# One S block per chunk prepared in the first layer of a four-layer graph network, with row sums shared by GpSimd

## Chip, core and metric

The kernel runs on one core of a Trainium2 chip. The metric is the device time of one execution in microseconds; it is 1621.63 us in the median of 3 runs (1618.66 to 1622.49).

## What is computed

Four layers over N = 4096 nodes with 128 features and a 4096 x 4096 matrix `adj` in fp32. After each layer x is replaced by layernorm(x + layer(x)).

```python
# layer 0
A = a * adj; A[i, i] += 1 - a
x = relu(((A / A.sum(axis=1, keepdims=True)) @ x) @ W.T + b)
# layer 1
msg = relu((adj @ x) @ W_msg.T + b_msg);  x = gru_cell(msg, x, ...)
# layer 2: attention with 4 heads over adj.T, exp(max(0.2 * C, C)), weights times adj again
# layer 3
h = z @ W + B
mask = (adj < 0.5) & ~eye
r = where(mask, adj, 1.0)
S = where(mask, exp(-(1 / r - 1 / mu) ** 2 / (2 * sigma ** 2)), 0.0)
out = S @ h
```

S depends on `adj` alone, so any of its blocks can be computed in an earlier layer that has the same block of `adj` in on-chip memory.

## The kernel before

Every layer walks the matrix in 8 chunks of 512 output nodes (CH), each chunk in 8 blocks of four 128 x 512 tiles. A block is 1 MB, 128 x 2048 in fp32. SP loads blocks into a ring of four slots; block b always lies in slot b % 4, and a load waits for the users of the block that lay there before. TensorE multiplies a block (`products`, L421, or `l3_block`, L678) in four fp32 matmuls, which the trace shows as eight records. The order on every engine is written out by hand, and semaphores (`wait_ge`, `then_inc`) order the engines among each other; each engine runs its own list in order.

Layer 0. TensorE accumulates a chunk in PSUM bank 0. VectorE also needs the row sums of the matrix: it copies block 0 to `rowacc` (L1134), adds the seven others (L1137), folds 2048 columns to 1024 and 512 (L1147, L1148), and TensorE makes the degree from that (`l0_degree`, L429). ScalarE takes the finished accumulator (`l0_take`, L738). The rest of chunk c - 1 (`l0_mix`, `l0_project`, `l0_residual`, `l0_finish`, `l0_transpose`) is done between the blocks of chunk c. The degree matmuls stand ahead of block 0 of the next chunk, which itself waits for the take. GpSimd has no work in this layer.

Layer 3 needs a block of S for each block of `adj`: `cut` (VectorE, adj where it is below 0.5), a seed of 1 / r (ScalarE, Ln and Exp, L972 and L974), `refine` (VectorE, one Newton step, L1398 and L1399), `sense` (ScalarE, Square and Exp, L980 and L982). Blocks 1, 3, 5 and 7 of each chunk (STORED) are prepared in layer 1, while they lie in the ring (`kept_cut`, `kept_seed`, `kept_refine`, `kept_sense`, `kept_store`), go to device memory (`s_dram`) and are loaded again in layer 3 (`load_s`). Blocks 0, 2, 4 and 6 (FRESH) are computed in layer 3 itself from fresh loads of `adj` (`load_r`). ScalarE's order there for each fresh block m is seed(m + 1), sense(m), with the take of the last chunk's sum behind the first sense of a chunk and three small rstd steps in the last but one. VectorE's is refine(m), cut(m + 2), with the residual and the finish of the last chunk behind the last two refines. For chunk 0 the order of blocks is 1, 3, 5, 0, 2, 4, 6, 7, and the end of layer 2 (`l2_transpose`, `l2_project`, `l2_keep_h`) stands between them.

Of the kernel before, what the change touches and what calls it, by code (L numbers as in the profile page):

```python
# [12 lines left out]
P = 128  # L13
# [3 lines left out]
CH = 512  # L17
# [24 lines left out]
FRESH = (0, 2, 4, 6)  # L42
STORED = (1, 3, 5, 7)
# [11 lines left out]
def block_order(c):  # L55

    return STORED[:3] + FRESH + STORED[3:] if c == 0 else tuple(range(NBLK))

# [39 lines left out]
def gnn_layers_kernel(nc, adjT, adj, x_nat, x_T, wpack, cpack, rpack, out):  # L98
# [5 lines left out]
    with ctx:  # L104
# [3 lines left out]
        def sem(name):  # L108
            return ctx.enter_context(nc.semaphore(name))
# [9 lines left out]
        rowacc = work[:, 0:BW]  # L119
# [59 lines left out]
        bank = [ps[:, i, :] for i in range(8)]  # L179

# [12 lines left out]
        def acc(c):  # L193

            return bank[0] if c % 2 else bank[7]
# [36 lines left out]
        kp_in = [sem(f"kept_loaded_{j}") for j in range(KEPT)]  # L232
# [15 lines left out]
        s_sel = sem("selections")  # L248

# [11 lines left out]
        def _(sp):  # L261
# [13 lines left out]
            def layer0(c, b):  # L275
                sp.wait_ge(l0_mult, c * NBLK + (b - RING + 1))
                sp.wait_ge(l0_sum, c * NBLK + (b - RING + 1))
                load(adjT, c, b)

            for b in range(RING, NBLK):  # L280
                layer0(0, b)
                if b == RING + 1:
                    sp.dma_start(xt[:, 0:2 * CH], x_T[:, 0:2 * CH]).then_inc(s_xt, 16)
            with sp.Fori(1, NCH) as c:
                for b in range(NBLK):
                    layer0(c, b)


            for b in range(RING):
                sp.wait_ge(l0_mult, NCH * NBLK - RING + b + 1)  # L290
                sp.wait_ge(l0_sum, NCH * NBLK - RING + b + 1)
                load(adjT, 0, b)
# [40 lines left out]
            for j in range(KEPT):  # L333
                sp.wait_ge(kp_out[j], 16 * NCH)
            sp.wait_ge(l2_mult, NCH * NT - 2)
            load_s(0, 1)
            load_s(0, 5)
            sp.wait_ge(l2_mult, NCH * NT)
            for b in STORED:
                if b not in (1, 5):  # L340
                    load_s(0, b)
                if b == 3:
                    load_r(RING - 1)
# [27 lines left out]


# [25 lines left out]
        def _(pe):  # L398
# [46 lines left out]
            def l0_chunk(c, tail, first_tail=False):  # L445
                for b in range(NBLK):
                    if tail and b == 0:
                        l0_degree(c - 1)
# [10 lines left out]
                    if tail and b == 4:  # L459
                        l0_transpose(c - 1, first_tail)  # L460
# [46 lines left out]
            def l1_chunk(c, tail, first=False, first_tail=False):  # L507
                for b in range(NBLK):
                    if first and b == 0:
                        l0_degree(NCH - 1)  # L510
                        pe.wait_ge(l0_norm, NCH - 1)
                    if first and b == NBLK - 1:
                        pe.wait_ge(l0_norm, NCH)
                    block_loaded(pe, 1, c, b)
                    products(acc(c), xb, b, l1_mult)
                    if first and b == 0:
                        l0_project(NCH - 1)
                    if first and b == 3:
                        l0_transpose(NCH - 1, False)
# [164 lines left out]
            l3_block(0, 1)  # L684
            l2_tail_numerators(NCH - 1)
            l3_block(0, 3)
            l3_block(0, 5)
            l3_block(0, 0)
            l2_transpose(NCH - 1)
            l3_block(0, 2)  # L690
            l2_project(NCH - 1)
            for b in block_order(0)[5:-1]:
                l3_block(0, b)
            pe.wait_ge(l2_h, NCH)
            l3_block(0, block_order(0)[-1])
# [8 lines left out]
        def _(act):  # L704
# [4 lines left out]
            act.preload_act_table_set(LN_EXP)  # L709
            act.wait_ge(s_bc_ps, 1)  # L710
# [23 lines left out]
            def l0_take(c, first=False):  # L734
# [3 lines left out]
                fn(agg[:, :], bank[0], ACT.Copy, scale=bc[:, R_AL:R_AL + 1]).then_inc(l0_acc_taken, 1)  # L738
# [5 lines left out]
            l0_take(0, first=True)  # L744
            rstd_seed(0, l0_var, l0_seed)
            l0_keep_xt(0)
            with act.Fori(1, NCH - 1) as c:
                o.enter(c, 1, 1)
                l0_take(c)
                rstd_seed(c, l0_var, l0_seed)  # L750
                l0_keep_xt(c)
            o.leave(NCH - 2)
# [92 lines left out]
            rstd_seed(NCH - 1, l0_var, l0_seed)  # L845
# [5 lines left out]
            kept_sense(0, 1)  # L851
            kept_seed(0, 3, fresh=True)
# [165 lines left out]
        def _(dve):  # L1018
# [81 lines left out]
            def l0_mix(c):  # L1100
                dve.wait_ge(l0_acc_taken, c + 1)
                v.scalar_tensor_tensor(out=agg2[:, :], in0=xt[:, chunk(c)], scalar=oma, in1=agg[:, :],
                                       op0=ALU.mult, op1=ALU.add).then_inc(l0_mixed, 1)

            def l0_residual(c):
# [3 lines left out]
                then(v.tensor_scalar(d0, bank[2][:, 0:TPC], bc[:, R_AL:R_AL + 1], oma, ALU.mult, ALU.add))  # L1109
                then(v.scalar_tensor_tensor(out=d1, in0=d0, scalar=0.0, in1=d0, op0=ALU.is_equal, op1=ALU.add))  # L1110
                then(v.reciprocal(d2, d1))
                then(v.scalar_tensor_tensor(out=d3, in0=d0, scalar=0.0, in1=d2, op0=ALU.not_equal, op1=ALU.mult))
                dve.wait_ge(l0_proj, c + 1)
                for t in range(TPC):
                    step(v.scalar_tensor_tensor(out=t0[:, t * P:(t + 1) * P], in0=bank[1][:, t * P:(t + 1) * P],
# [3 lines left out]
                then(v.scalar_tensor_tensor(out=pre[:, :], in0=t0[:, :], scalar=0.0, in1=xa[:, chunk(c)],  # L1119
                                            op0=ALU.max, op1=ALU.add))  # L1120
                variance(pre, l0_var)

            def l0_finish(c, first=False):
                rstd(l0_seed, c)
                normalise(pre, l0_norm, xb[:, chunk(c)])

            def l0_chunk(c, tail, first_tail=False):
                for b in range(NBLK):
                    block_loaded(dve, 0, c, b)
                    src = ring[:, b % RING, :, :].rearrange("p t q -> p (t q)")  # L1130
                    if b == 0:
                        if tail:
                            dve.wait_ge(l0_fold, c)
                        v.tensor_copy(rowacc, src).then_inc(l0_sum, 1)  # L1134
                    else:
                        dve.wait_ge(l0_sum, c * NBLK + b)
                        v.tensor_tensor(rowacc, rowacc, src, ALU.add).then_inc(l0_sum, 1)  # L1137
                    if not tail and b == RING + 1:
                        setup()
                    if tail and b == 0:  # L1140
                        l0_mix(c - 1)
                    if tail and b == 1:
                        l0_residual(c - 1)
                    if tail and b == 3:
                        l0_finish(c - 1, first_tail)
                dve.wait_ge(l0_sum, (c + 1) * NBLK)
                then(v.tensor_tensor(rowacc[:, 0:2 * CH], rowacc[:, 0:2 * CH], rowacc[:, 2 * CH:4 * CH], ALU.add))  # L1147
                v.tensor_tensor(rows[:, :], rowacc[:, 0:CH], rowacc[:, CH:2 * CH], ALU.add).then_inc(l0_fold, 1)  # L1148

            l0_chunk(0, tail=False)  # L1150
            dve.wait_ge(s_xt, 16)
            for i in range(RING):
                dve.wait_ge(s_xa[i], 16)
            l0_chunk(1, tail=True, first_tail=True)
            dve.wait_ge(s_xt_rest, 16)
            with dve.Fori(2, NCH) as c:
                o.enter(c, 2, PER_L0)
                l0_chunk(c, tail=True)
# [331 lines left out]
```

## Time and profile before

| what | value |
| --- | --- |
| median of 3 runs | 1621.63 us |
| profiled execution, time / span | 1621.5 us / 1619.5 us |
| TensorE busy (PE) | 1514.2 us, 94% |
| VectorE busy (DVE) | 1476.6 us, 91% |
| ScalarE busy (ACT) | 1011.0 us, 62% |
| GpSimd busy (POOL) | 780.9 us, 48% |
| read from / written to device memory | 273.37 MB / 35.65 MB |

Layer 0 ends near 253 us, layer 1 near 586, layer 2 near 1332. PE in the rows is the matmul engine and PEld its weight loads, which overlap it; SPq and ACTq are the DMA issues of those queues. In a timeline the columns are start, duration, engine, line, operation, output and inputs, shape, count, and in brackets the idle time ahead with what ended it. The duration of a matmul record includes the end of the pipeline, so starts are the better measure of pace.

### The profile page before, as it was taken

Reading aid. Unit: us, or ns where it says so; the run is one execution under the profiler, and the core shown is the slowest. Engines: PE = TensorE matmul, PEld = TensorE weight load, DVE = VectorE, ACT = ScalarE, POOL = GpSimd, SP = SyncE. Lnnn points to the kernel's source line nnn. Section 1 sums busy time; section 2 is a strip of 40 time slices with the busy share of each in tenths; the row PEclk is TensorE's granted clock in tenths of the full one; section 3 lists DMA queues with packets and bytes.
Section 4 is the critical chain, followed back from the end, with each engine's and each line's share of the span. In section 5 each row is a group of like instructions: output and inputs, shape, how many; then the busy total and the mean of one; then the engine's idle time right before and its main releaser. Section 6 shows DMA issues by size and latency. Waiting matters only on the chain.

```text
span 1619.5 us, 23691 instructions
## 1 busy us (share of the span) xinstructions
PE 1514.2 (94%) x8438; PEld 573.6 (35%) x8438; DVE 1476.6 (91%) x2104; ACT 1011.0 (62%) x1232; POOL 780.9 (48%) x271
## 2 busy tenths in 40 slices
PE   8999999899999869999999999999999996999887
PEld 3444444344444322232323223232322323333333
DVE  5888788899999879899999999999999997999996
ACT  1000005999999955565565665555565558999995
POOL 0000000111111149999999999999999980000000
PEclk9999999999999989999999999999999998999999
DMA  9777778989888812222222222222222235577761
GB/s 388 261 280 284 284 280 282 343 307 349 329 313 341 310 51 81 90 94 81 103 83 101 88 96 90 93 79 105 79 105 79 105 150 229 218 269 269 266 265 46
DMA packets 43862, 310.27 MB, mean 192 GB/s; under 512 B 4993, under 2 KB 4994, under 8 KB 6658
## 3 DMA queue, kind: packets, MB, share of 16 engines
q1 hardware_dynamic: 39026, 273.91, 45.7%
q10 hardware_dynamic: 4752, 35.13, 5.4%
q8 instruction: 66, 1.08, 0.3%
q14 instruction: 18, 0.15, 0.0%
HBM read 273.37 MB, written 35.65 MB: 191 GB/s over the span
## 4 chain that ended last, share of the span: by engine, by line
PE 59%; ACT 19%; DVE 13%; issue 6%; DMA 2%; POOL 1%; DVEq 0%; ACTq 0%; SPq 0%
PE ps L421 15%; PE ps L631 12%; PE ps L588 11%; PE ps L601 11%; DVE work L1336 3%; ACT work L765 3%; ACT work L980 3%; ACT work L972 3%; ACT work L974 3%; PE ps L678 2%; PE ps L471 2%; ACT work L982 2%; DMA ring<-in_adjT_dram 2%; ACT work L769 2%; ACT work L759 1%
## 5 line engine op out<-in xcount | busy, mean ns | idle before, releaser
L387 POOL TENSOR_TENSOR work<-work,ring 128x1536 f32<-128x1536 f32 (+1 forms) x256 | 741.7, 2949 | 11.5 <-DVE work L1336 11.5
L1336 DVE SCALAR_TENSOR_TENSOR work<-ps,wn,ring 128x512 f32<-128x512 f32 x1024 | 678.5, 744 | 17.5 <-ACT ps L883 14.8
L375 POOL TENSOR_TENSOR xa<-stage,bc 128x512 f32 x8 | 38.4, 4798 | 538.2 <-DVE stage L1095 538.2
L588 PE MATMUL ps<-work,en 128*1 128x512 f32 x1024 | 265.0, 593 | 8.0 <-DVE work L1336 8.0
L631 PE MATMUL ps<-work,gat 128*32 128x512 f32 x1280 | 265.5, 593 | 5.7 <-POOL work L387 5.7
L601 PE MATMUL ps<-work,gat 128*32 128x512 f32 x512 | 262.3, 594 | 6.3 <-ACT work L930 6.3
L678 PE MATMUL ps<-work,xt 128*128 128x512 f32 x512 | 233.9, 611 | 34.4 <-ACT work L982 34.4
L590 PE MATMUL ps<-work,wd_m 128*3 128x512 f32 x512 | 262.2, 594 | 0.0
L589 PE MATMUL ps<-work,wd_h 128*2 128x512 f32 x512 | 262.2, 594 | 0.0
L613 PE MATMUL ps<-ring,wd_a 128*3 128x512 f32 x512 | 262.1, 593 | 0.0
L631 PE MATMUL ps<-work,wp 128*32 128x512 f32 x512 | 261.8, 593 | 0.0
L421 PE MATMUL ps<-ring,xa 128*128 128x512 f32 x512 | 229.0, 603 | 7.4 <-DMA ring<-in_adjT_dram 6.9
L421 PE MATMUL ps<-ring,xb 128*128 128x512 f32 x512 | 229.1, 599 | 0.0
L927 ACT ACTIVATE work<-work 128x512 f32<-128x512 f32 x256 | 158.8, 620 | 50.8 <-DVE work L1336 49.8
L678 PEld LDWEIGHTS ps<-work,xt 128*128 128x128 f32 x512 | 97.0, 194 | 164.5 <-issue 111.4
L922 ACT ACTIVATE t<-ring 128x512 f32<-128x512 f32 x128 | 80.6, 630 | 113.8 <-PE ps L631 113.8
L421 PEld LDWEIGHTS ps<-ring,xa 128*128 128x128 f32 x512 | 97.2, 194 | 122.3 <-issue 113.4
L1137 DVE TENSOR_TENSOR work<-work,ring 128x2048 f32<-128x2048 f32 x56 | 128.2, 2290 | 10.7 <-DMA ring<-in_adjT_dram 9.4
L421 PEld LDWEIGHTS ps<-ring,xb 128*128 128x128 f32 x512 | 96.8, 193 | 113.5 <-issue 113.5
L605 PE MATMUL ps<-work,attd 128*32 128x512 f32 x256 | 130.9, 593 | 0.0
L631 PE MATMUL ps<-work,t 128*32 128x512 f32 x256 | 130.8, 592 | 0.0
L631 PEld LDWEIGHTS ps<-work,gat 128*32 128x32 f32 x1280 | 61.8, 110 | 153.1 <-issue 118.1
(204 smaller groups left out, 2630.5 us busy)
## 6 DMA issues: line engine op xcount, KB each, us to landing
ring<-in_adjT_dram SPq DMA_DIRECT2D x160, 1024.0 KB, 5.8
ring<-in_adj_dram SPq DMA_DIRECT2D x64, 1024.0 KB, 4.8
s_kept<-work ACTq DMA_DIRECT2D x32, 1024.0 KB, 7.7
work<-s_kept SPq DMA_DIRECT2D x32, 1024.0 KB, 4.8
out_dram<-stage SPq DMA_DIRECT2D x8, 256.0 KB, 5.7
xt<-in_x_T_dram ACTq DMA_DIRECT2D x1, 1536.0 KB, 8.1
xa<-in_x_nat_dram SPq DMA_DIRECT2D x1, 1024.0 KB, 13.0
wp<-in_wpack_dram SPq DMA_DIRECT2D x1, 704.0 KB, 15.6
```

The costliest lines, as they stand in the source:

```text
L387: nc.gpsimd.tensor_tensor(tau2[:, nt % NTAU, 0:k, :], tau[:, nt % NTAU, 0:k, :], a.unsqueeze(1).broadcast_to([P, k, CH]), ALU.mult).then_i ...
L421: last = mm(to, x[:, jt * P:(jt + 1) * P], ring[:, b % RING, t, :], start=(jt == 0), stop=(jt == NT - 1))
L588: mm(bank[5][h * FO:h * FO + 1, :], en[:, nt, h:h + 1], tau[:, slot, h, :], **flags)
L589: mm(bank[5][HALF * FO:HALF * FO + 2, :], wd_h[:, nt, :], tau[:, slot, HALF, :], **flags)
L590: mm(bank[5][MASKED * FO:MASKED * FO + 3, :], wd_m[:, nt, :], tau[:, slot, MASKED, :], start=(nt == 0), stop=False).then_inc(l2_den_read, 1)
L601: mm(bank[7][0:FO, :], g_m, tau2[:, slot, MASKED, :], **flags)
L605: mm(bank[7][2 * FO:3 * FO, :], neg_h[:, nt // 2 * FO:(nt // 2 + 1) * FO], tau2[:, slot, HALF, :], start=False, stop=(nt == NT - 1))
L613: last = mm(bank[5][MASKED * FO:MASKED * FO + 3, :], wd_a[:, nt, :], a, start=False, stop=(nt == NT - 1))
L631: last = mm(bank[4][h * FO:(h + 1) * FO, :], g, tau2[:, slot, h, :], **flags)
L678: last = mm(sum_bank(c), xt[:, jt * P:(jt + 1) * P], inv[:, b, t * CH:(t + 1) * CH], start=(b == order[0] and t == 0), stop=(b == order[-1 ...
L927: fn(tau2[:, slot, MASKED, :], tau[:, slot, MASKED, :], ACT.Square).then_inc(l2_c_sq, 1)
L1336: v.scalar_tensor_tensor(out=tau[:, nt % NTAU, h, :], in0=bank[h], scalar=wn[:, nt, h:h + 1], in1=a, op1=ALU.mult, op0=ALU.is_lt if h == M ...
```

## The change

One more block of S per chunk, block 4 (EARLY), is prepared ahead of time, in layer 0: VectorE cuts it (`early_cut`) and refines it (`early_refine`), ScalarE seeds and senses it (`early_seed`, `early_sense`) and issues the store (`early_store`). FRESH is left with three blocks, STORED has five. To fit this, layer 0's work is spread anew. The accumulator of the row sums moves to PSUM banks 4 to 7; ScalarE copies block 0 into it; VectorE adds blocks 1, 4, 6 and 7; GpSimd adds blocks 2 and 3, then block 1's slot (which holds block 5), into `total`, and folds. ScalarE, not VectorE, normalises. Semaphores put VectorE's steps with both operands in SBUF (`early_cut`, `early_refine`) and GpSimd's sums one after the other. TensorE's degree goes from ahead of block 0 to behind block 1, the transposes from behind block 4 to behind block 5. Chunk 0 of layer 3 runs in the order 1, 3, 5, 4, 0, 2, 6, 7, and the projection of layer 2's end stands ahead of block 2. The loops of layer 0 are unrolled.

```diff
-FRESH = (0, 2, 4, 6)
-STORED = (1, 3, 5, 7)
+FRESH = (0, 2, 6)
+STORED = (1, 3, 5, 7, 4)
+EARLY = 4
...
-    return STORED[:3] + FRESH + STORED[3:] if c == 0 else tuple(range(NBLK))
+    return (1, 3, 5, 4, 0, 2, 6, 7) if c == 0 else tuple(range(NBLK))
...
-        rowacc = work[:, 0:BW]
+        total = work[:, BW:2 * BW]
...
+        rowacc = ps[:, 4:8, :].rearrange("p a q -> p (a q)")
+        kr_e, ky_e = kr[:, KEPT - 1, :], ky[:, KEPT - 1, :]
...
+            def summed(c, b):
+
+                if b in (2, 3, 5):
+                    sp.wait_ge(l0_sum_g, 2 * c + (2 if b == 5 else 1))
+                elif b == 0:
+                    sp.wait_ge(l0_copied, c + 1)
+                else:
+                    sp.wait_ge(l0_sum, 4 * c + {1: 1, 4: 2, 6: 3, 7: 4}[b])
+                if b == EARLY:
+                    sp.wait_ge(e_cut, c + 1)
...
+            for c in range(NCH):
+                block_loaded(pool, 0, c, 2)
+                block_loaded(pool, 0, c, 3)
+                if c > 0:
+                    pool.wait_ge(l0_fold, c)
+                    pool.wait_ge(e_inv, c)
+                add(total, flat(2), flat(3), ALU.add).then_inc(l0_sum_g, 1)
+                block_loaded(pool, 0, c, 5)
+                pool.wait_ge(l0_sum_g, 2 * c + 1)
+                add(total, total, flat(1), ALU.add).then_inc(l0_sum_g, 1)
+                pool.wait_ge(l0_sum, 4 * (c + 1))
+                add(total[:, 0:2 * CH], total[:, 0:2 * CH], total[:, 2 * CH:4 * CH], ALU.add).then_inc(l0_half, 1)
+                pool.wait_ge(l0_half, c + 1)
+                if c > 0:
+                    pool.wait_ge(l0_deg, c)
+                add(rows[:, :], total[:, 0:CH], total[:, CH:2 * CH], ALU.add).then_inc(l0_fold, 1)
...
-                    if tail and b == 0:
-                        l0_degree(c - 1)
                     block_loaded(pe, 0, c, b)
...
-                    if tail and b == 4:
+                    if tail and b == 1:
+                        l0_degree(c - 1)
+                    if tail and b == 5:
                         l0_transpose(c - 1, first_tail)
...
+            early_seed(0)
+            for c in range(1, NCH):
+                l0_take(c - 1, first=c == 1)
+                l0_copy(c)
+                early_sense(c - 1)
+                l0_rstd_seed(c - 1)
+                early_store(c - 1)
+                l0_normalise(c - 1)
+                l0_keep_xt(c - 1)
+                early_seed(c)
...
             l0_take(NCH - 1)
             kept_seed(0, 0, fresh=True)
-            rstd_seed(NCH - 1, l0_var, l0_seed)
+            early_sense(NCH - 1)
+            early_store(NCH - 1)
+            l0_rstd_seed(NCH - 1)
+            l0_normalise(NCH - 1)
             kept_seed(0, 1, fresh=True)
...
+            def l0_add_pool(c):
+
+                dve.wait_ge(l0_sum_g, 2 * (c + 1))
+                dve.wait_ge(l0_sum, 4 * c + 3)
+                v.tensor_tensor(rowacc, rowacc, total, ALU.add).then_inc(l0_added, 1)
+                dve.wait_ge(l0_added, c + 1)
...
+            for c in range(NCH):
+                if c > 0:
+                    l0_mix(c - 1)
+                l0_add(c, 1, 1)
...
+                if c > 0:
+                    early_refine(c - 1)
+                    l0_residual(c - 1)
+                l0_add(c, 4, 2)
+                if c == 0:
+                    setup()
+                    dve.wait_ge(s_xt, 16)
...
+                if c > 0:
+                    l0_scale(c - 1)
+                early_cut(c)
+                l0_add(c, 6, 3)
+                l0_add_pool(c)
+                l0_add(c, 7, 4)
...
-            dve.wait_ge(l0_fold, NCH)
+            l0_mix(NCH - 1)
             kept_cut(0, 0, fresh=True)
-            l0_mix(NCH - 1)
+            early_refine(NCH - 1)
             l0_residual(NCH - 1)
-            l0_finish(NCH - 1)
+            l0_scale(NCH - 1)
             kept_cut(0, 1, fresh=True)
```

## Rows read from the trace of the kernel before

**Rows 1.** Stretches: busy PE, PEld, DVE, ACT, POOL (records), clock, DMA share, GB/s.
```profile
74.60:104.50 29.90, 29.82 (x85) 14.41 (x84) 25.47 (x38) 1.69 (x5) 0.00 (x0) 1.00 0.79 281
...
373.30:411.95 38.65, 37.16 (x100) 17.15 (x99) 36.09 (x39) 37.51 (x30) 5.30 (x1) 1.00 0.88 332
...
1394.70:1426.80 32.10, 28.97 (x68) 12.33 (x68) 31.71 (x34) 31.78 (x22) 0.00 (x0) 1.00 0.69 268
```

**Rows 2.** ScalarE's timeline in layer 3: take, seed (two steps), sense (two steps).
```profile
1579.41 0.58 ACT L986 ACTIVATE agg<-ps 128x512 f32<-128x512 f32 x1
1579.89 1.99 ACT L972 ACTIVATE work<-ring,sc 128x2048 f32<-128x2048 f32 x1
1581.91 1.91 ACT L974 ACTIVATE work<-work 128x2048 f32<-128x2048 f32 x1
1583.73 1.99 ACT L980 ACTIVATE work<-work,sc 128x2048 f32<-128x2048 f32 x1
1585.75 2.00 ACT L982 ACTIVATE work<-work,sc 128x2048 f32<-128x2048 f32 x1
```

**Rows 3.** Groups by form, 1394.7 to 1587.7 us: count, busy us, mean ns.
```profile
L1399 DVE SCALAR_TENSOR_TENSOR work<-ring,work 128x2048 f32<-128x2048 f32 x25 | 57.3, 2292 | 0.9
```

**Rows 4.** TensorE's timeline, the last four blocks of the kernel.
```profile
1595.56 14.00 PE L678 MATMUL ps<-work,xt 128*128 128x512 f32 x32 [0.63 <-ACT work L982]
```

**Rows 5.** Timelines of ScalarE, TensorE and VectorE, first chunk of layer 3.
```profile
1354.80 1.99 ACT L980 ACTIVATE work<-work,sc 128x2048 f32<-128x2048 f32 x1
...
1386.47 0.60 ACT L986 ACTIVATE agg<-ps 128x512 f32<-128x512 f32 x1 [1.17 <-PE ps L678]
...
1358.88 6.23 PE L678 MATMUL ps<-work,xt 128*128 128x512 f32 x8 [5.68 <-ACT work L982]
...
1377.58 15.72 PE L678 MATMUL ps<-work,xt 128*128 128x512 f32 x32 [7.24 <-ACT work L982]
...
1366.04 0.69 DVE L1315 TENSOR_TENSOR xt<-ps,bc 128x512 f32<-128x512 f32 x1 [6.41 <-PE ps L576]
```

**Rows 6.** Timelines of TensorE and ScalarE in layer 0, at two chunk boundaries.
```profile
43.26 5.26 PE L421 MATMUL ps<-ring,xa 128*128 128x512 f32 x8
...
193.35 0.95 PE L429 MATMUL ps<-ones,rows 128*128 128x1 f32 x8
194.38 3.67 PE L421 MATMUL ps<-ring,xa 128*128 128x512 f32 x8
197.89 1.05 PE L435 MATMUL ps<-wp,agg 128*128 128x128 f32 x8
198.78 13.90 PE L421 MATMUL ps<-ring,xa 128*128 128x512 f32 x32
...
193.55 0.69 ACT L738 ACTIVATE agg<-ps,bc 128x512 f32<-128x512 f32 x1 [9.62 <-PE ps L421]
```

**Rows 7.** Groups of GpSimd by form, whole span: busy us, mean ns.
```profile
L387 POOL TENSOR_TENSOR work<-work,ring 128x1536 f32<-128x1536 f32 x128 | 448.0, 3500 | 11.5 <-DVE work L1336 11.5
...
L375 POOL TENSOR_TENSOR xa<-stage,bc 128x512 f32 x8 | 38.4, 4798 | 538.2 <-DVE stage L1095 538.2
```

**Rows 8.** VectorE: timeline at layer 2's end; group of layer 2; group of layer 3.
```profile
1324.86 13.07 DVE L1391 SCALAR_TENSOR_TENSOR ring<-ring 128x2048 f32<-128x2048 f32 x3
...
L1336 DVE SCALAR_TENSOR_TENSOR work<-ps,wn,ring 128x512 f32<-128x512 f32 x1024 | 678.5, 744 | 17.5 <-ACT ps L883 14.8
...
L1412 DVE TENSOR_TENSOR ps<-ps,xb 128x512 f32<-128x512 f32 x6 | 4.2, 699 | 0.2
```

**Rows 9.** DMA issues, median us to landing; the chain, start and us.
```profile
ring<-in_adjT_dram SPq DMA_DIRECT2D x160, 1024.0 KB, 5.8
...
13.11 10.62 DMA ring<-in_adjT_dram
```

**Rows 10.** ScalarE's timeline: last take of layer 0, first sense of layer 1.
```profile
253.36 0.69 ACT L738 ACTIVATE agg<-ps,bc 128x512 f32<-128x512 f32 x1 [9.62 <-PE ps L421]
...
271.41 2.01 ACT L765 ACTIVATE work<-work,sc 128x2048 f32<-128x2048 f32 x1
```

More of the change, by code:

```diff
@@ L231, in gnn_layers_kernel @@
         kp_out = [sem(f"kept_stored_{j}") for j in range(KEPT)]
[L232 removed]
+        kp_in = [sem(f"kept_loaded_{j}") for j in range(NS)]
         l1_mult, l1_acc_taken, l1_msg_ps, l1_msg, l1_rz, l1_n_ps, l1_gates, l1_npre, l1_n, l1_pre, l1_pre_tr, l1_var, \
@@ L248, in gnn_layers_kernel @@
         s_sel = sem("selections")
+        l0_copied, l0_sum_g, l0_added, l0_half, l0_rstd = (
+            sem("l0_" + n) for n in ("block_copied", "blocks_summed_pool", "pool_sum_added", "rows_half", "rstd"))
+        e_cut, e_seed, e_inv, e_s, e_out = (sem("early_" + n) for n in ("cut", "seed", "inverse", "s", "stored"))
         l3_cut, l3_seed, l3_inv, l3_s, l3_mult, l3_acc_taken, l3_tr, l3_var, l3_rseed, l3_norm, l3_stored = (
@@ L337, in _ @@
             load_s(0, 5)
+            load_s(0, 4)
             sp.wait_ge(l2_mult, NCH * NT)
[L339 to L343, printed above, removed]
+            load_s(0, 3)
+            load_r(RING - 1)
+            load_s(0, 7)
             def store(c):
@@ L517, in l1_chunk @@
                         l0_project(NCH - 1)
+                    if first and b == 1:
+                        l0_degree(NCH - 1)
                     if first and b == 3:
@@ L1118, in l0_residual @@
                 o.settle()
-                then(v.scalar_tensor_tensor(out=pre[:, :], in0=t0[:, :], scalar=0.0, in1=xa[:, chunk(c)],
+                then(v.scalar_tensor_tensor(out=pre[:, :], in0=bank[1], scalar=0.0, in1=xa[:, c * CH:(c + 1) * CH],
                                             op0=ALU.max, op1=ALU.add))
[L1121 to L1158, printed above, removed]
-            o.leave(NCH - 2)
+                for t in range(TPC):
+                    step(v.bn_stats(st[:, t, :], pre[:, t * P:(t + 1) * P]))
@@ new lines, in l0_residual, with l0_scale @@
+                o.settle()
+                for t in range(TPC):
+                    step(v.bn_aggr(l0_mv[:, t, :], st[:, t, :]))
+                o.settle()
+                v.tensor_scalar(l0_ve, l0_mv[:, :, 1], EPS, None, ALU.add).then_inc(l0_var, 1)
+            def l0_scale(c):
+                dve.wait_ge(l0_seed, c + 1)
+                then(v.scalar_tensor_tensor(out=l0_n2, in0=n1[:, :], scalar=-0.5, in1=l0_ve,
+                                            op0=ALU.mult, op1=ALU.mult))
+                then(v.scalar_tensor_tensor(out=rs[:, :], in0=l0_n2, scalar=1.5, in1=y0[:, :],
+                                            op0=ALU.add, op1=ALU.mult))
+                v.scalar_tensor_tensor(out=nm[:, :], in0=l0_mv[:, :, 0], scalar=-1.0, in1=rs[:, :],
+                                       op0=ALU.mult, op1=ALU.mult).then_inc(l0_rstd, 1)
@@ new lines, in early_cut, with early_refine @@
+            def early_cut(c):
+                dve.wait_ge(l0_sum_g, 2 * (c + 1))
+                a = ring[:, EARLY % RING, :, :].rearrange("p t q -> p (t q)")
+                v.scalar_tensor_tensor(out=kr_e, in0=a, scalar=CUTOFF, in1=a, op0=ALU.is_lt, op1=ALU.mult)\
+                    .then_inc(e_cut, 1)
+            def early_refine(c):
+                dve.wait_ge(e_seed, c + 1)
+                then(v.tensor_tensor(kr_e, kr_e, ky_e, ALU.mult))
+                v.scalar_tensor_tensor(out=ky_e, in0=kr_e, scalar=2.0, in1=ky_e, op0=ALU.subtract, op1=ALU.mult)\
+                    .then_inc(e_inv, 1)
```

120 lines of the change are left out of this document (78 added, 42 removed).

## The prediction

> **What bounds the kernel now.** The busy line of the page is an average over four layers, so I went first to stretches of one chunk per layer [rows 1]. Three are seen there. In layer 0 a chunk takes 29.90 us and TensorE is busy for 29.82 of them, VectorE for 25.47, ScalarE for 1.69, GpSimd for none: TensorE bounds, and 28 us of ScalarE and all of GpSimd lie idle. In layer 1 a chunk takes 38.65 us with ScalarE busy for 37.51. In layer 3 a chunk takes 32.10 us with ScalarE at 31.78, VectorE at 31.71 and TensorE at 28.97. So layer 3 is bound by ScalarE and VectorE together; a cut in one alone would bring nothing. The change cuts both. After that I read ScalarE's, VectorE's and TensorE's timelines of layer 3 for the order inside a chunk, and those of the two hand-overs, where nothing is periodic.
>
> **Layer 3, a steady chunk.** A fresh block costs ScalarE a seed of 2.02 + 1.82 = 3.84 us and a sense of 2.02 + 1.91 = 3.93 from start to start; the take of the sum costs 0.48 [rows 2]. Four blocks, the take and 0.5 for three small rstd steps (the rest of the period) make 32.1. VectorE pays three steps of 2.29 each, about 6.7 us per fresh block with their overlaps (L1391, L1398, L1399 are of one size) [rows 3]; four are 26.9 and its tail steps are the 5 us left. With three blocks ScalarE needs 3 x 7.77 + 1.0 = 24.3, VectorE 20.2 + 5 = 25.2. Late next is TensorE: the last 32 matmul records, four blocks, take 14.00 less 0.27 of pipeline end [rows 4], 3.43 per block, 27.45 for eight; the four transposes take half of the 0.89 of eight like them [rows 6]. Floor 27.9.
>
> The chunk won't reach that floor, because of ScalarE's order. Let TensorE start a chunk at 0. ScalarE takes the last chunk's sum at 0.31, when the last matmul has ended, then seeds block 6 (0.79 to 4.63), and only then senses block 2, which ends at 4.63 + 2.02 + 2.00 = 8.65. TensorE wants block 2 after two blocks and the transposes, at 7.3, and gets it at 8.70: a stall of 1.4. The other fresh blocks are in time: block 6 at about 21 against 22.3, the next block 0 at about 28 against 29.3 (behind VectorE's residual from 7.5, refine 6, cut, finish and refine 0, which end near 24). Period 8.70 + 6 x 3.43 = 29.3 us.
>
> **Layer 3, first chunk.** Before, TensorE stalls at 1358.88 (5.68 us) and 1377.58 (7.24), and the take is at 1386.47, so chunk 1 starts at 1386.2 [rows 5]. Part of it is a circle: the projection sits behind the late block 2, VectorE's keep of h waits 6.41 us for it, and the next cut is behind that. After, four stored blocks come first and the projection stands ahead of block 2. Block 2 is still sensed at 1358.8. Block 6 is sensed one seed later, 1358.7 + 3.84 + 4.02 = 1366.6; block 7 ends at 1373.5; chunk 1's block 0 is sensed at 1366.5 + 3.84 + 4.02 = 1374.4. The idle before block 6 is 4 us. After the idles of before, 32 records took 15.72 instead of 14.00 [rows 4, 5]: part of them at 1.2 instead of 2.4 GHz. I add 1.0 (bounds 0 and 6). Chunk 1 starts at 1375.4, 10.8 earlier.
>
> Chunks 1 to 7 took 1609.3 - 1386.2 = 223.1. Now 28.8 for chunk 1, whose take is ahead of its start, and 6 x 29.3: 204.4, saving 18.7. The 10.2 us behind the last matmul stay. **Layer 3: -29.5**; bounds -38.6 (the floor throughout) and -24.5 (the whole clock bound).
>
> **Layer 0, TensorE.** Before, the degree matmuls (193.35 to 194.30) run just while ScalarE takes the accumulator (193.55 to 194.24), and block 0 follows at 194.38 [rows 6]: they were free there. Now they stand behind block 1, and the wait for the take stays. Eight matmuls of that kind cost 0.89 from start to start (197.89 to 198.78), in chunks 1 to 7: **+6.2 us** (bounds 0 and 7), period 30.8.
>
> **Layer 0, what must hide below 30.8.** ScalarE gains a copy of 1.9, seed 3.8, sense 3.9, four normalises (1.6, estimate) and a store issue: 11.5 beside 1.7. VectorE: four adds and the pool sum at 2.3, cut 2.2, refine 4.5, residual 4.4 (what seven adds, copy, fold, mix and finish leave of 25.47), mix and scale 1.3: 24, as before. A sum from PSUM is seen at 512 columns only, 0.699 us; 2.292 at 2048 [rows 3, 8] is 1.04 ns per further column on the same line, so I take 2.3 for it; the upper bound is four times the 744 ns of L1336, 3.0. GpSimd: 3.50 us for 1536 columns, 2.28 ns each [rows 7], so 4.7 for a sum of 2048 and 3.5 for both folds. Its upper bound is L375, 4.8 us for 512 columns, 9.4 ns each [rows 7]: 19 us for a sum. I take 2.28: L387 ran beside VectorE steps with one operand in PSUM, as the new sums do, L375 amid steps with both in SBUF.
>
> The waits form a circle: refine of the chunk before (ends 8.7 into the chunk), sum of blocks 2 and 3 (13.4), sum with block 1 (18.1), cut (20.3), add 6, pool sum, add 7 (27.2), ScalarE's copy, add 1, refine. Its length is 2 x 4.7 + 9.1 + 8.7 = 27.2, so 3.6 under the period. SP queues behind the same waits: the load into block 4's slot is held for the cut and lands 5.8 later [rows 9], 26.1 against 30.8; block 6's is held for the first sum, 19.2 against 22.8. Both are covered, and cost 1 us per us once the cover is gone. The layer then moves 9.4 MB in 30.8 us, 307 GB/s; layer 1 shows 332 [rows 1]. In chunk 0 the cut stands behind the setup, so chunk 1's first load goes out near 37.6 and lands near 43.4; TensorE started there at 43.26 anyway [rows 6]. Zero.
>
> **Weighing a page.** With GpSimd at work three cuts with both operands in SBUF took 13.07 us, 4.36 each instead of 2.2, while the steps with one PSUM operand average 744 ns [rows 8]. The Trainium skill (SBUF — State Buffer, Who interferes with whom) says the shared pair is an exclusive lock between a GpSimd read and a VectorE step with two SBUF inputs, not one with a single SBUF input. By that rule a sum that met a cut would add up to 2.3 us, and the order written here leaves none to meet; the trace agrees.
>
> **Entry of layer 1.** The last early block lies there now. ScalarE bounds from here on; it reached its first sense at 271.41, 18.05 after the take at 253.36, and ran without a gap after it [rows 10]. The new chain from the take: mix and cut to 3.6, refine 8.2, degree on TensorE 9.9, residual 14.5, scale 15.8, second cut 18.0, seed 21.9, keep 22.4, sense at 22.5. **+4.5 us** (bounds 3.9, the early sense alone, and 9). The new wait for the take at layer 1's first block costs under 1 us on an engine that doesn't bound there. Layer 2 isn't touched.
>
> **Sum.** -29.5 + 6.2 + 4.5 = -18.8. The profiled execution has a span of 1619.5 and a time of 1621.5, 0.1 under the median: 1602.7.
>
> **Rivals.** (a) Slower: adds fed from PSUM hold the port after all and stretch GpSimd's sums as the cuts were, twofold. A sum is then 9.4, the circle 36.6, and layer 0 grows by 5.8 x 7 = 41: 1644. It decides from a circle of 33.5, a sum of 7.9 us. Against it speak rows 7 and 8, for it only L375.
> (b) Ring loads late in layer 0: adds at 3.0, and landings of up to the 10.6 us of the first chunk [rows 9]. The first sum ends at 14.1, block 6 lands at 24.7 against 22.8: 1.9 per chunk at the most, 1616; midway 1609.
> (c) TensorE's floor in layer 3, if ScalarE's order costs nothing: 1593.6.
> (d) It doesn't do what it says: layer 3 keeps its 32 us, held by another wait of the in-order queues, and only the first chunk gains: 1621.5 + 10.7 - 10.8 = 1621.4.
>
> **Chances.** Forecast 0.62 (own range 1597 to 1608), (a) 0.08, (b) 0.17, (c) 0.08, (d) 0.05. Faster by over 0.3% (about what a measurement of this kernel can tell from no change) 0.87, same 0.05, slower 0.08. The range goes from (c) through most of (b): 1592 to 1614.
>
> **What would show it.** Layer 3's chunks at 29.3 with TensorE waiting 1.4 us for a sense ahead of block 2 and ScalarE near 24 busy; layer 0's chunks at 30.8 with TensorE full and GpSimd's sums at 4.7; layer 1's first sense 22.5 after the take. Wrong it is if TensorE waits for the ring in layer 0, if a 2048-column sum exceeds 7 us, or if layer 3's period is 28 or 32.

## The result and the profile after

The changed kernel runs in 1606.24 us (median of 4 runs, 1606.13 to 1607.96), the kernel before in 1622.06 in the same series. The ratio is 0.9904 with an interval of 0.9885 to 0.9924, so it is 0.8 to 1.2% faster. The profiled execution has a span of 1604.3 us against 1619.5: 15.2 less, where the forecast said 18.8 less.

The busy line of the page after:

```profile
PE 1508.5 (94%) x8438; PEld 572.0 (36%) x8438; DVE 1413.6 (88%) x2024; ACT 1045.2 (65%) x1280; POOL 882.9 (55%) x303
```

Stretches of one chunk of the kernel after (window, length, then busy time of PE, PEld, DVE, ACT and POOL with counts, clock, DMA share, GB/s), for layer 0 twice, layer 1 and layer 3; they answer to [rows 1]:

```profile
78.10:108.90 30.80, 29.93 (x84) 14.26 (x85) 23.48 (x32) 13.23 (x15) 11.40 (x3) 1.00 0.82 303
201.25:232.00 30.75, 29.93 (x84) 14.23 (x85) 23.42 (x32) 13.19 (x15) 13.19 (x5) 1.00 0.80 304
385.90:424.50 38.60, 36.79 (x98) 17.01 (x97) 36.16 (x38) 37.35 (x30) 5.38 (x1) 1.00 0.89 331
1389.30:1418.60 29.30, 28.16 (x69) 12.58 (x68) 23.41 (x30) 24.48 (x17) 0.00 (x0) 1.00 0.76 287
```

In layer 3 ScalarE went from 31.78 to 24.48 busy and the chunk from 32.1 to 29.3. In layer 0 the chunk grew from 29.90 to 30.8, with 23.4 of VectorE, 13.2 of ScalarE and 13 of GpSimd beside TensorE. TensorE's timeline of one chunk of layer 0 after (start, duration, what ended the idle ahead in brackets) shows what fills it:

```profile
201.25 3.67 PE L449 MATMUL ps<-ring,xa 128*128 128x512 f32 x8 [0.84 <-ACT ps L775]
204.75 1.05 PE L463 MATMUL ps<-wp,agg 128*128 128x128 f32 x8
205.64 3.60 PE L449 MATMUL ps<-ring,xa 128*128 128x512 f32 x8
209.08 0.95 PE L457 MATMUL ps<-ones,rows 128*128 128x1 f32 x8
209.89 13.98 PE L449 MATMUL ps<-ring,xa 128*128 128x512 f32 x32
223.71 0.60 PE L431 MATMUL ps<-ident,xb 128*128 128x128 f32 x4
224.14 7.03 PE L449 MATMUL ps<-ring,xa 128*128 128x512 f32 x16
232.02 3.67 PE L449 MATMUL ps<-ring,xa 128*128 128x512 f32 x8 [0.84 <-ACT ps L775]
```

The period is 232.02 - 201.25 = 30.77. The degree matmuls take 0.81 of it, from 209.08 to 209.89, and the wait for ScalarE's take, 0.84, is still there. No wait is for the ring.

Layer 3, TensorE's timeline, first chunk and the start of the second, then ScalarE's sense of chunk 1's block 0 and its takes that begin chunks 1 and 2:

```profile
1372.65 5.40 PE L708 MATMUL ps<-work,xt 128*128 128x512 f32 x8 [2.68 <-ACT work L1057]
1380.41 15.70 PE L708 MATMUL ps<-work,xt 128*128 128x512 f32 x32 [2.36 <-ACT work L1057]
1395.95 0.60 PE L431 MATMUL ps<-ident,agg 128*128 128x128 f32 x4
1397.69 22.58 PE L708 MATMUL ps<-work,xt 128*128 128x512 f32 x52 [1.14 <-ACT work L1057]
```

```profile
1386.12 2.00 ACT L1057 ACTIVATE work<-work,sc 128x2048 f32<-128x2048 f32 x1
1389.28 0.60 ACT L1061 ACTIVATE agg<-ps 128x512 f32<-128x512 f32 x1 [1.16 <-PE ps L708]
1389.77 1.99 ACT L1047 ACTIVATE work<-ring,sc 128x2048 f32<-128x2048 f32 x1
...
1395.63 2.00 ACT L1057 ACTIVATE work<-work,sc 128x2048 f32<-128x2048 f32 x1
1418.59 0.60 ACT L1061 ACTIVATE agg<-ps 128x512 f32<-128x512 f32 x1 [1.41 <-PE ps L708]
```

Chunk 1's one gap is where the forecast put it: take, seed (1389.77), sense (ending 1397.63), and TensorE starts block 2 at 1397.69 after 1.14 idle. The takes are 29.31 apart.

The span falls into these parts, each from start to start of the same instruction in the two traces:

| part | before to after | forecast |
| --- | --- | --- |
| layer 0 up to the last take | 253.36 to 261.99: +8.63 | +6.2 |
| last take to layer 1's first sense | 18.05 to 22.14: +4.09 | +4.5 |
| from there to layer 3's first seed | 1062.15 to 1063.20: +1.05 | 0 |
| layer 3 | -28.97 | -29.5 |

The third is what the first seed's shift, 1333.56 to 1347.33 = +13.77, leaves, and it is scatter. The same stretch takes 1067.05 us in the trace of the first experiment below, whose layers 0 to 2 are those of the kernel before, against 1062.15 in the kernel before itself. In the eleven other traces told below with layers 1 and 2 as in the kernel after (but for six small copies in two of them) it takes 1062.2 to 1066.3. What sets it in one execution or another is not shown.

### The profile page after: what moved, and what is told of

Its sections match the earlier page's. It is cut to its first block, busy times and chain, and to the rows that moved or that the text cites. A ratio compares the mean times of both kernels' runs of the same rounds, so it can differ in the third digit from the quotient of the medians.

```text
span 1604.3 us, 23371 instructions
## 1 busy us (share of the span) xinstructions
PE 1508.5 (94%) x8438; PEld 572.0 (36%) x8438; DVE 1413.6 (88%) x2024; ACT 1045.2 (65%) x1280; POOL 882.9 (55%) x303
## 4 chain that ended last, share of the span: by engine, by line
PE 65%; ACT 14%; DVE 13%; issue 6%; DMA 2%; POOL 1%; DVEq 0%; ACTq 0%; SPq 0%
PE ps L449 13%; PE ps L661 12%; PE ps L618 12%; PE ps L631 11%; PE ps L708 10%; ACT work L836 3%; DVE work L1443 3%; PE ps L499 2%; DMA ring<-in_adjT_dram 2%; DVE work L1316 2%; ACT work L840 1%; DVE work L1311 1%; ACT work L830 1%; DVE work L1317 1%; ACT work L1055 1%
## 5 line engine op out<-in xcount | busy, mean ns | idle before, releaser
L449 PE MATMUL ps<-ring,xa 128*128 128x512 f32 x512 | 230.4, 604 | 17.2 <-DMA ring<-in_adjT_dram 12.1
L708 PE MATMUL ps<-work,xt 128*128 128x512 f32 x512 | 226.2, 602 | 14.5 <-ACT work L1057 13.0
L661 PEld LDWEIGHTS ps<-work,gat 128*32 128x32 f32 x1280 | 62.0, 110 | 151.7 <-issue 120.7
L631 PEld LDWEIGHTS ps<-work,gat 128*32 128x32 f32 x512 | 55.8, 110 | 166.3 <-issue 139.2
```

Source lines behind the costliest of these rows:

```text
L449: last = mm(to, x[:, jt * P:(jt + 1) * P], ring[:, b % RING, t, :], start=(jt == 0), stop=(jt == NT - 1))
L631: mm(bank[7][0:FO, :], g_m, tau2[:, slot, MASKED, :], **flags)
L661: last = mm(bank[4][h * FO:(h + 1) * FO, :], g, tau2[:, slot, h, :], **flags)
L708: last = mm(sum_bank(c), xt[:, jt * P:(jt + 1) * P], inv[:, b, t * CH:(t + 1) * CH], start=(b == order[0] and t == 0), stop=(b == order[-1 ...
```

## Experiments

All ratios are to the kernel before; differences "to after" are between medians.

**Each half alone.** First layer 3 with five stored blocks, and layer 0 as before; block 4's S is not computed, and block 1's is loaded in its place:

```diff
-FRESH = (0, 2, 4, 6)
-STORED = (1, 3, 5, 7)
+FRESH = (0, 2, 6)
+STORED = (1, 3, 5, 7, 4)
...
-                sp.dma_start(inv[:, b, :], s_dram[c * NS + STORED.index(b)]).then_inc(kp_in[STORED.index(b)], 16)
+                sp.dma_start(inv[:, b, :], s_dram[c * NS + STORED.index(b) % KEPT]).then_inc(kp_in[STORED.index(b)], 16)
```

> The kernel before with the changed layer 3 only: layers 0 to 2 as before, three fresh blocks per chunk, and block 4's S is not computed at all (block 1's stored S is loaded in its place, so the result of layer 3 is another). This is the gain without its price. My sum says 29.0 to 29.5 us less than before, near 1593. If part of that gain is only there because the layers ahead end differently, it is smaller.

Measured: 1592.11 us, ratio 0.9803 (0.978 to 0.9825), 30.5 under the kernel before. Then layer 0 with its early block, and layer 3 as before:

```diff
-FRESH = (0, 2, 6)
-STORED = (1, 3, 5, 7, 4)
+FRESH = (0, 2, 4, 6)
+STORED = (1, 3, 5, 7)
...
-                act.dma_start(s_dram[c * NS + STORED.index(EARLY)], ky_e).then_inc(e_out, 16)
+                act.dma_start(s_early[c], ky_e).then_inc(e_out, 16)
```

> The changed layers 0 and 1 with the layer 3 of before: block 4 of S is prepared and stored and never read, four fresh blocks per chunk. The price without the gain. From the two traces, layer 3 starts 13.8 us later, so near 1636; my prediction had 10.7, near 1633. If price and gain share something (stores and loads at once), the two halves do not add up to the whole change of -15.2.

Measured: 1634.43, ratio 1.0063 (1.0039 to 1.0087), 11.8 over. The two medians add up to -18.7, the whole gives -15.8. The traces tell the parts more closely: layer 3 is 28.9 shorter in the first (285.94 to 257.07 from its first seed to the end) and 29.0 in the whole change; in the second, layer 0 is 10.0 longer up to the last take and the entry of layer 1 4.1. The halves are independent within the scatter. The gain is layer 3's, the price layer 0's and the entry of layer 1's.

**ScalarE's order in layer 3.** In chunks 1 to 7 block 2 is sensed before block 6 is seeded:

```diff
                 for j in range(begin, NF):
                     m = c * NF + j
+                    early = c > 0 and j == NF - 2
+                    if early:
+                        sense(m)
                     if m + 1 < NM:
                         seed(m + 1)
-                    sense(m)
+                    if not early:
+                        sense(m)
```

> The changed kernel, but in chunks 1 to 7 of layer 3 ScalarE senses block 2 before it seeds block 6. If ScalarE's order is what holds the period at 29.3 us, block 2 is sensed 5.4 us into the chunk, ahead of the 7.3 at which TensorE wants it: period 28.0, TensorE's wait ahead of block 2 gone, total 9 us less, near 1597. If the stall of 1.1 to 1.4 us there has another cause (the transposes, VectorE's chain, the loads), the period stays at 29.3 and the total at 1606; if the next wait is close behind, something between.

Measured: 1597.59, ratio 0.9844 (0.982 to 0.9867), 8.65 under after. TensorE's timeline in layer 3 has no wait in the steady chunks:

```profile
1380.45 7.13 PE L708 MATMUL ps<-work,xt 128*128 128x512 f32 x16 [2.36 <-ACT work L1057]
...
1395.62 27.99 PE L708 MATMUL ps<-work,xt 128*128 128x512 f32 x64
1423.44 0.60 PE L431 MATMUL ps<-ident,agg 128*128 128x128 f32 x4
1423.88 27.99 PE L708 MATMUL ps<-work,xt 128*128 128x512 f32 x64
```

The period is 28.26, TensorE's floor. So the 1.05 us between 29.31 and it came from the order of two steps alone, as the forecast's derivation of 29.3 said, not from ScalarE's or VectorE's load. Over the seven periods that is 7.3 us. The other 1.25 of the 8.5 between the spans lie in chunk 0, where the edit changes nothing: blocks 6 and 7 ran at a granted clock of 1.00 here (16 records in 7.13, first line) and of 0.76 in the kernel after, behind the same idle of 2.36. Two other traces below, with layer 3 as in the kernel after, have the short first chunk too.

**The degree matmuls.** One of four columns in place of four of one, which leaves out the degrees of three row tiles of four:

```diff
-                for t in range(TPC):
-                    last = mm(bank[2][:, t:t + 1], rows[:, t * P:(t + 1) * P], ones[:, 0:1], start=True, stop=True)
+                last = mm(bank[2][:, 0:TPC], rows[:, 0:P], ones[:, 0:TPC], start=True, stop=True)
```

> The kernel after, with one degree matmul of four columns for each chunk of layer 0 in place of four (seen as eight of 0.95 us in the profile's group, weight loads beside); the degrees of three row tiles of four are left out, so the output differs. If the degree's time on TensorE is what lengthened layer 0's chunks (30.77 us against 29.9 before), about 0.65 us x 7 come back: 1601.7. If the sum on GpSimd or the wait for the take sets the period, 1606 as the kernel after.

Measured: 1600.23, ratio 0.9862 (0.984 to 0.9884), against 1606.18 for the kernel after in the same series. TensorE's timeline:

```profile
205.72 0.28 PE L456 MATMUL ps<-ones,rows 128*128 128x4 f32 x2
205.86 13.98 PE L449 MATMUL ps<-ring,xa 128*128 128x512 f32 x32
235.83 0.28 PE L456 MATMUL ps<-ones,rows 128*128 128x4 f32 x2
```

The period fell to 30.11, by 0.66, just what the matmuls lost (0.81 to 0.14). TensorE's own list sets layer 0's pace, and the degree is the price of the new place. Seven periods and the same saving ahead of layer 1's chain make 5.3 of the 5.95.

**The old place for the degree.** It was free there before; this puts it back:

```diff
+                    if tail and b == 0:
+                        l0_degree(c - 1)
                     block_loaded(pe, 0, c, b)
...
-                    if tail and b == 1:
-                        l0_degree(c - 1)
```

> The changed kernel with TensorE's degree matmuls back ahead of block 0. I said that moving them cost 0.86 us per chunk. In the changed kernel the folds on GpSimd end 0.8 us after block 0's start, so TensorE should now wait for them: chunk of layer 0 at 31.5 to 31.8 and not 30.8, total +5 to +7. If the degree would have been free there, the chunk falls to 29.9 and the total by 6.

Measured: 1638.52 (3 runs), ratio 1.0085 (1.006 to 1.0111), 32 over after: the expectation missed widely. TensorE's timeline:

```profile
216.04 7.03 PE L449 MATMUL ps<-ring,xa 128*128 128x512 f32 x16
226.09 1.26 PE L457 MATMUL ps<-ones,rows 128*128 128x1 f32 x8 [3.02 <-POOL rows L399]
227.21 5.16 PE L449 MATMUL ps<-ring,xa 128*128 128x512 f32 x8
```

and GpSimd's:

```profile
197.91 4.55 POOL L390 TENSOR_TENSOR work<-ring 128x2048 f32<-128x2048 f32 x1 [6.55 <-DVE work L1242]
208.51 4.51 POOL L393 TENSOR_TENSOR work<-work,ring 128x2048 f32<-128x2048 f32 x1 [6.04 <-DMA ring<-in_adjT_dram]
...
224.78 1.26 POOL L399 TENSOR_TENSOR rows<-work 128x512 f32<-128x512 f32 x1
232.66 4.55 POOL L390 TENSOR_TENSOR work<-ring 128x2048 f32<-128x2048 f32 x1 [6.62 <-DVE work L1242]
```

I had costed the wait for one fold. But the fold hangs on VectorE's adds, these on GpSimd's second sum, that sum on the load of block 5 (6.04 us of idle), and the load on blocks 0 and 1 in TensorE, which now stand behind the fold: a circle through TensorE, of 232.66 - 197.91 = 34.75 us here. The chunks take 34.6 to 36.5. After the gap of 3.02 us the next block takes 5.16 instead of 3.67, with a granted clock of 0.70 in its stretch. Against 29.90 in the kernel before, the old place costs some 4.8 a chunk or more, the new one 0.87.

**Is GpSimd's chain covered?** One of its sums done twice, which lengthens the circle by 4.5 to 4.7:

```diff
+                add(total, flat(2), flat(3), ALU.add).then_inc(l0_again, 1)
+                pool.wait_ge(l0_again, c + 1)
                 add(total, flat(2), flat(3), ALU.add).then_inc(l0_sum_g, 1)
```

> The changed kernel with GpSimd's first sum of each chunk done twice, 4.6 us more ahead of everything that waits for it. Block 6's load is held for that sum: it then goes out at 18 into the chunk and lands 7 us later at 25, where TensorE wants it at 22.8: 2.2 us per chunk, total +14, near 1620, and TensorE shows waits for the ring. If only the circle of waits counts (26.9 + 4.6 = 31.5 against 30.8), +5; if nothing of it is near, 0.

Measured: 1618.87 (8 runs), ratio 0.9969 (0.9954 to 0.9984), 12.6 over after. TensorE now waits for the ring behind block 5:

```profile
200.25 7.13 PE L452 MATMUL ps<-ring,xa 128*128 128x512 f32 x16 [1.46 <-DMA ring<-in_adjT_dram]
```

The load of block 6 is held for the first sum. By the forecast's own numbers that cover was 3.6 us, and the circle's the same. In the trace the six periods between layer 0's takes from chunk 1 on are 32.0 on average, 1.2 over the 30.77 of the kernel after, for a sum that is 4.6 longer: 3.4 were covered. Of the rest 2.5 are in chunk 0 and 2.6 at the entry of layer 1 (24.77 from take to sense against 22.14). This is rival (b)'s mechanism, one sum away.

**The port and the order by semaphores.** Rival (a) rested on VectorE's adds from PSUM holding up GpSimd. First the row sums put back into SBUF:

```diff
-        rowacc = ps[:, 4:8, :].rearrange("p a q -> p (a q)")
+        rowacc = work[:, 0:BW]
...
             l0_mix(NCH - 1)
+            dve.wait_ge(l0_sum, 4 * NCH)
```

> The changed kernel with the accumulator of the row sums in SBUF and not in PSUM, so that VectorE's adds have two operands in SBUF. If such steps and GpSimd's sums exclude each other, the add of block 4, which falls into GpSimd's second sum, and the adds and cuts that meet the folds are stretched by up to 4.5 us, VectorE's circle grows from 27 by 2 to 5 us, and a chunk of layer 0 from 30.8 to 31 to 33: total +2 to +14. If they don't, durations stay at 2.3 and 4.6 and the total at 1606.

Measured: 1607.56, ratio 0.9895 (0.9868 to 0.9922). One sum of a chunk is stretched, and so are two adds, in GpSimd's and VectorE's timelines:

```profile
211.18 4.54 POOL L390 TENSOR_TENSOR work<-ring 128x2048 f32<-128x2048 f32 x1 [6.85 <-DVE work L1242]
215.87 6.38 POOL L393 TENSOR_TENSOR work<-work,ring 128x2048 f32<-128x2048 f32 x1
```

```profile
203.29 3.19 DVE L1222 TENSOR_TENSOR work<-work,ring 128x2048 f32<-128x2048 f32 x1 [1.15 <-ACT work L744]
215.35 2.53 DVE L1222 TENSOR_TENSOR work<-work,ring 128x2048 f32<-128x2048 f32 x1
```

In the kernel after, the same sum takes 4.52 and every add 2.30. Then the kernel after without the two waits that keep cut and refine away from the sums:

```diff
-                    pool.wait_ge(e_inv, c)
...
-                dve.wait_ge(l0_sum_g, 2 * (c + 1))
```

> The changed kernel without the two waits that order VectorE's two-operand steps and GpSimd's sums: GpSimd's first sum doesn't wait for the refine, the early cut doesn't wait for the second sum. Under an exclusive port they then stretch each other (refine 2.3 to up to 6.8, sum 4.6 to up to 9), but both orders have the same work, and layer 0 has some 3 us of slack per chunk: total within 3 us of 1606. If the order is what keeps layer 0 hidden, it grows by 2 us per chunk or more, 1620 and up.

Measured: 1604.38, ratio 0.9879 (0.9853 to 0.9905), not to be told from after. The refine and the cut run into GpSimd's sums in VectorE's timeline:

```profile
186.00 4.96 DVE L1234 SCALAR_TENSOR_TENSOR work<-ring 128x2048 f32<-128x2048 f32 x1
207.13 6.48 DVE L1240 SCALAR_TENSOR_TENSOR work<-work 128x2048 f32<-128x2048 f32 x1
```

instead of 2.29 each. In both kernels TensorE's period stays 30.77 to 30.78. The contention is real, 0.2 to 4.2 us per meeting, and layer 0's chunks cover it. Only the entry of layer 1 is longer with the row sums in SBUF, 23.19 from take to sense against 22.14, as VectorE's last adds end later there. What the semaphores buy in this kernel isn't to be seen in the medians.

**The start.** The forecast held chunk 0's cut behind the setup to cost nothing. Here it is put in the middle of the setup, ahead of what waits for other engines:

```diff
-            def setup():
+            def setup(between):
...
+                between()
...
-                    setup()
+                    setup(lambda: early_cut(0))
...
-                early_cut(c)
+                if c > 0:
+                    early_cut(c)
```

> The changed kernel, but in chunk 0 the cut of block 4 stands in the middle of VectorE's setup, right behind what TensorE waits for, and not behind the whole of it. If this cut holds back the first load of chunk 1 (issued at 38.2, landed at 45.2 in the changed kernel), the load goes out near 34, TensorE starts chunk 1 near 42 and not at 45.4, and the total falls by 3 us, near 1603. If bandwidth holds it (the 1.5 MB of x transposed are under way then), it lands at 44 or later and the total stays within 1 us.

Measured: 1600.98, ratio 0.9858 (0.9834 to 0.9882), 5.3 under after; by spans 4.2. Of that, 1.1 may be scatter of the start: in a second trace of the kernel after TensorE started chunk 1 at 44.55 and not at 45.44, and layer 0's takes from then on are 1.1 earlier. TensorE's timeline at the start of chunk 1 in the kernel after, and in this one:

```profile
45.44 5.61 PE L449 MATMUL ps<-ring,xa 128*128 128x512 f32 x8 [5.16 <-DMA ring<-in_adjT_dram]
```

```profile
42.97 3.67 PE L449 MATMUL ps<-ring,xa 128*128 128x512 f32 x8 [2.30 <-DMA ring<-in_adjT_dram]
```

The first load goes out at 34.62 instead of 38.20, 3.58 earlier, and takes longer. TensorE starts 2.47 earlier and at the full clock at once, which is another 1.94. The granted clock in the stretch of that block, in the kernel after and in this one:

```profile
45.44:50.88 5.44, 5.44 (x8) 2.39 (x9) 3.50 (x3) 1.65 (x1) 3.31 (x2) 0.64 0.95 392
```

```profile
42.97:46.48 3.51, 3.51 (x9) 1.60 (x10) 2.09 (x3) 1.88 (x1) 2.12 (x1) 1.00 1.00 425
```

The 0.64 is a mean of the two levels, 1.2 and 2.4 GHz: part of the block ran at the lower one.

**All together.** The order of layer 3, the split setup, and VectorE's six selection copies (L1345 to L1351) moved ahead of chunk 7's cut; and the same with the transposes behind block 7, in TensorE's gap, and ScalarE's keep of them behind its next take:

```diff
+                if c == NCH - 1:
+                    selections()
```

```diff
-                    if tail and b == 5:
+                    if tail and b == NBLK - 1:
                         l0_transpose(c - 1, first_tail)
```

> The kernel after with three edits together: layer 3's evaluation asked for before the next seed, the first chunk's load of layer 0 released ahead of the rest of the setup, and the selection copies of VectorE moved ahead of the last chunk's early cut, where GpSimd is not folding. If the gaps that the separate runs closed are independent of each other, 1606.2 - 8.6 - 5.3 and up to 1 for the copies: about 1591.5 (1588 to 1595). If layer 3 or the entry of layer 1 takes the early start of layer 0 back in a wait, about 1597.

> The kernel of best, with layer 0's four transposes of a chunk moved from the middle of the chunk to behind its last block, into the time in which TensorE waits for ScalarE's take of the chunk. If TensorE's own work sets layer 0's period of 30.77 us, 0.44 us x 7 go: about 3 below best, 1588.5. If the chain over the take and the first block sets it, or the transposes only lengthen the gap, no difference from best.

> The kernel after unchanged, as a reference on the same chip for the three others: 1606 (1603 to 1609), 0.990 of the kernel before.

Measured in one series:

| kernel | median | ratio |
| --- | --- | --- |
| after, again | 1606.18 | 0.9896 (0.9877 to 0.9914) |
| all three | 1594.06 | 0.9824 (0.9804 to 0.9843) |
| with the transposes moved | 1592.80 | 0.9812 (0.9793 to 0.9831) |

12.1 under after, where 14.7 was expected. Layer 3's 8.5 and the start's 4.2, both by spans, make 12.7, with the 1.25 and 1.1 of scatter named above in them; in the trace of all three layer 3 is 7.8 shorter than in the kernel after and layer 0 3.9. The copies bring nothing. In the kernel after, one of them met a fold of GpSimd, in VectorE's timeline:

```profile
261.30 2.29 DVE L1349 TENSOR_TENSOR wp<-ident 128x1 f32<-128x1 f32 x1
```

(0.15 us alone). In their new place another of them, a copy of 128 x 32, met GpSimd's second sum and took 2.07 instead of 0.17, and the first sense of layer 1 comes 22.14 us behind the take in both kernels. The transposes' 0.43 a chunk did leave the period:

```profile
195.98 3.67 PE L449 MATMUL ps<-ring,xa 128*128 128x512 f32 x8 [0.41 <-ACT ps L777]
225.31 0.60 PE L431 MATMUL ps<-ident,xb 128*128 128x128 f32 x4
226.32 3.67 PE L449 MATMUL ps<-ring,xa 128*128 128x512 f32 x8 [0.41 <-ACT ps L777]
```

It is 30.34. The spans differ by 2.2, the medians by 1.3 with intervals that overlap. In chunk 2 TensorE once waits for the ring, 0.43.

## Why the prediction was right, and where it wasn't

The forecast was 1602.7 in a range of 1592 to 1614, faster at 0.87. The result, 1606.24, is in the range and faster; the gain was 15.8 against 18.9.

- **Layer 3, steady chunk**: 29.3 forecast, 29.31 measured, and the gap ahead of block 2 by the cause named. The order experiment confirms it: without the seed in between, the floor. That floor is 28.26, not 27.9: eight blocks take 27.82 there, 3.48 each, not 3.43. So the floor of rival (c) can be had, but by an edit that this change doesn't have.
- **Layer 3, first chunk**: -10.8 forecast, -10.96 measured, in part by luck. The senses came when the forecast has them (block 0's of chunk 1 ended at 1388.12, 0.05 from the forecast's 1374.4 + 13.77), but they didn't set chunk 1's start, as it said: the take waited 1.16 for TensorE, until 1389.28. TensorE was late because of the clock: blocks 6 and 7 of this chunk and 0 and 1 of the next took 15.70, against 14.00 at the full clock, where I had added 1.0. Block 2 before them, behind an idle of 2.68, took 5.40 at a granted clock of 0.67, 1.8 more than a block at the full clock, which only shortened the idle ahead of block 6 to 2.36 where 4 was expected. The take so wasn't ahead of chunk 1's start, and chunk 1 took 29.31 from take to take, not 28.8: that is the 0.5 by which layer 3 missed.
- **Layer 0, steady**: +0.89 a chunk forecast, +0.87 measured (30.77 against 29.90). The quarter-degree experiment takes away 0.67 of degree matmuls and gets 0.66 back, so the degree, 0.81 of the period, makes nearly all of it.
- **Layer 0, what must hide**: all of it did. GpSimd's sums took 4.5 where 4.7 was taken, adds from PSUM 2.30. Rival (a) fell in the traces: no sum of GpSimd is stretched beside them. That the cover is thin is shown by the doubled sum.
- **The port**: the rule cited ahead (the Trainium skill, SBUF — State Buffer, Who interferes with whom) is borne out by the traces for steps with two tensors: 6.38 against 4.52 with two SBUF operands, no stretch with one in PSUM. But I had left half of it out: the same section excepts VectorE's 2-port modes from what it says of a single SBUF input, and names tensor_scalar among the operations that can enter them. The trace agrees in that a tensor_scalar of the setup with one tensor input took 4.05 instead of 0.28 (next point); whether it ran in such a mode, no run shows. The price was misread too. The three cuts of 13.07 us in the kernel before aren't 4.36 each. The first took 8.66: it waited until the third of three GpSimd instructions in a row had ended, at 1331.37, and then took 2.15. The other two took about 2.2 each. The first cut, and the last of the three GpSimd instructions:

```profile
1324.86 8.66 DVE L1391 SCALAR_TENSOR_TENSOR ring<-ring 128x2048 f32<-128x2048 f32 x1
```

```profile
1329.03 2.34 POOL L387 TENSOR_TENSOR work<-work,ring 128x1024 f32<-128x1024 f32 x1
```

  So a meeting doesn't double a step, as "up to 2.3 us" and the twofold sums of rival (a) have it; the step that comes second waits for the rest of the other's, as the refine that went from 2.29 to 6.48 did.
- **Layer 0, chunk 0: "Zero". This is the step that failed.** The forecast set a load landing "near 43.4" against TensorE's start at 43.26 and called it level. Measured, the load went out at 38.20, 0.6 later than forecast, and took 6.99, not 5.8, so TensorE started at 45.44. In the chain of waits of the kernel after, the early part is:

```profile
25.52 0.48 DVE attd L1106
...
26.19 4.05 DVE attd L1113
...
38.20 6.99 DMA ring<-in_adjT_dram
```

  The larger share, 1.2 of the 2.18, is the load's own time, for which the forecast had taken the median of all loads. The 0.6 lies in VectorE's setup. The step at 26.19, a TENSOR_SCALAR of 32 x 128, takes 0.28 the three times that it runs alone. Here it met GpSimd's second sum, which ended at 30.17. The 3.77 us reach the end only in small part, since TensorE, which waits for what follows it, was busy with other things for most of them:

```profile
32.09 1.10 PE L441 MATMUL ps<-attd,wp 128*128 128x512 f32 x2 [0.97 <-DVE sc L1118]
```

  It is worth 0.97 at the most. The start cost 2.18, and with the longer time at the lower clock in chunk 1 (its period is 32.71; 31.49 before) 2.5 in all; in the second trace of the kernel after, with the same stretched step but a faster landing, 1.4. Level with zero slack should have been a bound from 0 to a few us, not zero. I had asked which cuts and sums would meet in the periodic part, and not what else of VectorE runs beside GpSimd now, nor how long a load takes at the start.
- **Entry of layer 1**: +4.5 forecast, +4.09 measured; the sense came 22.14 after the take instead of 22.5.
- **Layers 1 and 2**: 0 forecast, 1.05 in this pair of traces, less than one execution differs from another.

By the parts the 3.6 us missing in the span are the start's 2.4, the 1.05 of layers 1 and 2, 0.5 in layer 3, less 0.4 at the entry. The start can be mended: with the split setup TensorE begins chunk 1 at 42.97, ahead even of the 43.26 of the kernel before, and without the loss of clock that both kernels had there.

## What to carry to other kernels

Moving work from a stage that two engines bound into one that a third bounds paid here. Its new queues have to be costed as a circle, and the few microseconds that the bounding engine itself gains (0.87 a chunk for four matmuls in a new place) counted. Once a stage has slack on the loaded engines, the order of two steps on one of them can decide the rest: swapping a seed and a sense was worth 7.3 us, half as much as the whole change. A start that comes out level with another has no slack; cost what stands ahead of it on every engine, the setup too, and a first load by first loads. When a matmul is moved back to where it was free, follow all that now hangs on it around to itself.

## What the runs showed of the hardware

- VectorE and GpSimd, both on SBUF operands, excluded each other per instruction and not by share: whichever came second was longer by what the first had left. A step of 0.28 us took 4.05, one of 0.15 took 2.29, a refine of 2.29 took 6.48, and a GpSimd sum of 4.52 took 6.38. One cut of VectorE took 8.66: it waited for the GpSimd instruction under way and for the two behind it. A small step can so be the costliest. The 0.28 us step has one tensor and a per-partition scalar as inputs, so two tensors are not needed for it. With one operand in PSUM 2048 columns took 2.30 beside GpSimd's 4.5.
- A block of layer 0 took TensorE 3.67 us after a wait of 0.84 or 2.30, and 5.61 after one of 5.16; in the kernel with the degree in its old place 5.16 after one of 3.02. The granted clock was 1.00 in the stretches of the short ones and 0.64 to 0.70 in the long ones. These waits so cost 1.9 and 1.5 us beyond their own length. The length of the wait alone doesn't decide it: in layer 3 blocks 6 and 7, behind an idle of 2.36 us in both, ran at 1.00 in one trace and at 0.76 in another.
- GpSimd's add of two fp32 operands of 2048 columns takes 4.51 to 4.56 us from SBUF, VectorE's 2.29.
